# Attention core of a macaron block: PSUM divided as four score banks and three single maximum banks, values two groups behind, and the causal mask taken from extra rows and GpSimd

## The diff under test

- The eight PSUM banks are divided otherwise: three single banks for the maximum pass (also for the transposes of outputs and maxima), four for the scores in every step, one for the values as before. The two-bank units of the first maximum pass ("max two") stay.
- A unit of the maximum pass covers one half of the partitions and one bank; there are 38 units per step in place of 19, and `reduce_max` reads one bank.
- The values of a group are computed two groups behind, after its first uses and ahead of head 0's scores; the reads of the output bank move with them.
- The two mask matmuls per head and diagonal group of the scores are gone. Seven extra rows ("stairs", steps of 16 columns) stand in the operands, so the product itself is -1e30 where the key's step of 16 is behind the query's; the diagonal 128 columns use 61 rows and are a matmul of their own, and the remaining columns another with 54 rows. What is left inside the steps is set to 0 by GpSimd in `probs`, two instructions of two heads each per diagonal group, and the values of such a group wait for them.
- The stairs are loaded once into each of the four row slots by eight DMAs; the floor of `maxp` is set by GpSimd and no longer loaded.

```diff
-        ring_b, o_ps = bank[4:7], bank[7]
-        wide_b = ring_b + bank[2:4]
+        ring_a, ring_b, o_ps = bank[0:3], bank[3:7], bank[7]
...
+            def load_stairs(slot):
+                for c in range(2):
+                    for a in range(2):
+                        for j in range(2):
+                            sp.dma_start(rows[slot][a * RG + N_ROWS:a * RG + ROWS_DIAG, c, j, :].bitcast(F32),
+                                         stair_scr[c]).then_inc(rows_in[slot], 16)
...
             load_rows(0, slice(HALF, S))
+            load_stairs(0)
             load_rows(1)
+            load_stairs(1)
...
+            def mask_probs(s, u):
+                for i in range(2):
+                    pool.wait_ge(probs_done, (s * NG + u) * QH + 2 * (i + 1))
+                    block = probs[:, u % 3, 2 * i:2 * i + 2, 0:P]
+                    pool.affine_select(block, block, [[0, 2], [1, P]], ALU.is_ge, 0.0, base=0,
+                                       channel_multiplier=-1).then_inc(probs_masked, 1)
+            for s in range(NQ):
+                for u in DIAGONAL:
+                    mask_probs(s, u)
...
+            def max_bank(r, unit, slot):
+                chunks, js, a = unit
+                own = slice(a * RG, a * RG + ROW_MAX)
+                blocks = [(c, j) for c in chunks for j in js]
+                for i, (c, j) in enumerate(blocks):
+                    t, half, width, diag = chunk(*c)
+                    ins = pe.matmul(ring_a[r][:, i * width:(i + 1) * width],
+                                    rows[slot][own, 0, j, t * P:(t + 1) * P],
+                                    rows[slot][own, 1, j, half * HALF:half * HALF + width],
+                                    start=True, stop=not diag)
+                    for k in range(2 if diag else 0):
+                        ins = pe.matmul(ring_a[r][:, (i + 1) * width - P:(i + 1) * width],
+                                        steps[a * RG:(a + 1) * RG, k, :], mask[a * RG:(a + 1) * RG, k, :],
+                                        start=False, stop=k == 1)
+                return ins
...
                 width = (b + 1) * HALF - q0
                 ps, ago = bank_b(s, u, h)
...
-                own, j = slice(h % 2 * RG, h % 2 * RG + N_ROWS), h // 2
-                ins = pe.matmul(ps[:, 0:width], rows[slot][own, 1, j, kt * P:(kt + 1) * P],
-                                rows[slot][own, 0, j, q0:q0 + width], start=True, stop=not diag)
-                for k in range(2 if diag else 0):
-                    own = slice(h % 2 * RG, (h % 2 + 1) * RG)
-                    ins = pe.matmul(ps[:, 0:P], mask[own, k, :], steps[own, k, :], start=False, stop=k == 1)
+                atleast(pe, probs_done, s * (NG * QH) + (QH * u + h + 1 - ago))
+                j = h // 2
+                for first, last, n in ((0, P, ROWS_DIAG), (P, width, N_ROWS)) if diag else ((0, width, N_ROWS),):
+                    own = slice(h % 2 * RG, h % 2 * RG + n)
+                    if first < last:
+                        ins = pe.matmul(ps[:, first:last], rows[slot][own, 1, j, kt * P:(kt + 1) * P],
+                                        rows[slot][own, 0, j, q0 + first:q0 + last], start=True, stop=True)
                 ins.then_inc(ring_b_done, 1)
 
             def values(s, u):
-                pe.wait_ge(probs_done, s * (NG * QH) + QH * (u + 1))
+                if diag:
+                    turn = len(DIAGONAL) * (s + u // NG) + DIAGONAL.index(u % NG)
+                    pe.wait_ge(probs_masked, 2 * turn + 2)
+                else:
+                    pe.wait_ge(probs_done, s * (NG * QH) + QH * (u + 1))
...
-                        if h == QH - 1 and behind:
-                            if s == 0 and u == 1:
-                                pe.wait_ge(v_clipped, NT)
-                            values(s, u - 1)
+                        if h == V_PLACE and 0 <= group - BEHIND < NQ * NG:
+                            values(s, u - BEHIND)
```

More of the change, by code:

```diff
@@ L55 @@
 N_ROWS = ROW_MAX + PARTS
+STEP = 16
+N_STEPS = P // STEP - 1
+ROWS_DIAG = N_ROWS + N_STEPS
 RG = P // 2
@@ L88, with halves_of @@
 FIRST_UNITS = EARLY_UNITS + WIDE_UNITS + [(((4, 1),), (0, 1))] + LATE_UNITS
[L89 to L92, removed]
+assert len(FIRST_UNITS) == 20
+def halves_of(*units):
+    return [(chunks, js, a) for chunks, js in units for a in range(2)]
+WIDE = halves_of(*WIDE_UNITS)
+NARROW = halves_of(*LATE_UNITS, *EARLY_UNITS[1:])
+UNITS = halves_of((((0, 0), (4, 1)), (0, 1)))
+for i in range(0, len(NARROW), 2):
+    UNITS += WIDE[i:i + 2] + NARROW[i:i + 2]
+UNITS += WIDE[len(NARROW):]
+assert len(UNITS) == 38
 KEY_GROUPS = [(b, kt, max(b * HALF, kt * P), kt // HT == b) for b in range(2) for kt in range((b + 1) * HT)]
@@ L96 @@
 HALF_END = (HT - 1, NG - 1)
+DIAGONAL = [g for g in range(NG) if KEY_GROUPS[g][3]]
 LAG = 6
+BEHIND = 2
+V_PLACE = 0
 def groups_of(s):
@@ L107, in reduce_work @@
 def reduce_work(unit):
-    chunks, js = unit
-    return 2 * len(chunks) * len(js) * chunk(*chunks[0])[2] / 960 + 0.14
+    chunks, js, a = unit
+    return len(chunks) * len(js) * chunk(*chunks[0])[2] / 960 + 0.14
 def steps_of(s):
@@ L115, in steps_of @@
     if s < 0:
-        uses[0][0] = [("max", u) for u in FIRST_UNITS]
+        uses[0][0] = [("max two", u) for u in FIRST_UNITS]
         return uses
@@ L148, in steps_of @@
     return uses
-OUT_PLACE = {1: LAG + 2, 0: (LAG + HT + 2) % NG}
+OUT_PLACE = {1: LAG + 1 + BEHIND, 0: (LAG + HT + 1 + BEHIND) % NG}
 MAX_PLACE = 1
@@ L154 @@
 EARLY_FROM = 4
-WHILE_MOVED = 5
-MAX_BEHIND = 2
+WHILE_MOVED = 10
+MAX_BEHIND = 4
 def n_uses(s):
@@ L164, in use_base, with macaron_block @@
     return sum(n_uses(r) for r in range(-1, s))
-def macaron_block(nc, x_in, w_ffn, w_qkv, w_out, ln_w, ln_b, ident_in, steps_in, mask_in, floor_in,
+def macaron_block(nc, x_in, w_ffn, w_qkv, w_out, ln_w, ln_b, ident_in, steps_in, mask_in, stairs_in,
                   bias_q, bias_k, out):
@@ L256, in macaron_block @@
         v_ps = bank[4:6]
-        ring_b, o_ps = bank[4:7], bank[7]
-        wide_b = ring_b + bank[2:4]
-        proj_ps, attnT_ps = bank[4:6], bank[2:4]
-        lnT_ps[4] = [bank[i] for i in (6, 1, 7, 0)]
+        ring_a, ring_b, o_ps = bank[0:3], bank[3:7], bank[7]
+        proj_ps, attnT_ps = bank[4:6], bank[1:3]
+        lnT_ps[4] = [bank[i] for i in (6, 3, 7, 0)]
         qk_scr = nc.dram_tensor("qk_scr", (DT, 2, PARTS, P, S), F32, kind="Internal").ap()
@@ L267, in macaron_block @@
                     for i, n in enumerate((N_BIAS, N_BIAS + PARTS))]
+        stair_scr = nc.dram_tensor("stair_scr", (2, N_STEPS, S), F32, kind="Internal").ap()
         ident_loaded = sem("ident_loaded")
@@ L284, in macaron_block @@
         v_ones = sem("v_ones")
+        maxp_floor = sem("maxp_floor")
         ln_stats = sem("ln_stats")
@@ L324, in macaron_block @@
         probs_done = sem("probs_done")
+        probs_masked = sem("probs_masked")
         pv_done = sem("pv_done")
@@ L352, in wait_raw, with pair_a, bank_a @@
             eng.wait_ge(raw_in[(r0 + parity) % 2], (k + (r0 - (r0 + parity) % 2 + 2)) * 8)
-        def unit_a(s, k):
+        def pair_a(k):
+            return k % 2, 2
+        def bank_a(s, k):
             if s >= NQ - 1:
                 return 0, 1
-            return k % 2, 2
+            use = use_base(s) - use_base(0) + k
+            return use % RING, RING if use >= RING else use + 1
         def bank_b(s, u, h):
[L363 to L369, removed]
+            return ring_b[(QH * u + h) % len(ring_b)], len(ring_b)
         def lnT_bank(l, t):
@@ L385, in use_of @@
             raise ValueError(use)
-        constants = ((steps, steps_in), (mask, mask_in), (maxp, floor_in), (lnw, ln_w), (lnb, ln_b))
+        constants = ((steps, steps_in), (mask, mask_in), (lnw, ln_w), (lnb, ln_b))
         V_LEAD = len(v_ps)
+        n_stairs_dma = 8
         n_rows_dma = 2 * (len(Q_RUNS) + len(K_RUNS) + 2)
-        for kind in range(-1, NQ):
-            assert kind == NQ - 1 or n_uses(kind) % 2 == 0
         early = [use for place in steps_of(-1) for uses in place for use in uses][:EARLY]
@@ L437, in _ @@
                              src.rearrange("g a r j t -> (g a r j) t")).then_inc(bias_moved, 16)
+            sp.dma_start(stair_scr, stairs_in).then_inc(bias_moved, 16)
             load_ffn(0)
@@ L465, in _ @@
                     sp.wait_ge(qk_done, 2 * NT)
-                    sp.wait_ge(bias_moved, 2 * 16)
+                    sp.wait_ge(bias_moved, 3 * 16)
                     load_rows(0, slice(0, HALF), rows_early)
@@ L494, in _ @@
                     load_rows(s + 2)
+                    if s + 2 < SLOTS:
+                        load_stairs(s + 2)
             load_ffn(1)
@@ L527, in _ @@
             pool.memset(v_aug[:, :, :], 1.0).then_inc(v_ones, 1)
+            pool.memset(maxp[:, :, :, :, :], MASKED).then_inc(maxp_floor, 1)
             for l in range(1, 4):
@@ L683, in max_unit @@
                 return ins
```

(63 more changed lines are left out.)

## What the kernel has to compute

```
x = x + 0.5 * ffn(layernorm(x))            # x is 1024 tokens x 512, float32; ffn is silu(gate) * up, then down, 1376 wide
x = x + attention(layernorm(x))
x = x + 0.5 * ffn(layernorm(x))

attention(x):
  q, k, v = split(clip(x @ w_qkv.T, -8, 8))
  q, k = layernorm(q) * w + b, layernorm(k) * w + b
  32 heads of 16 channels
  scores = q @ k.T / 4 + slope[head] * (key - query),  -inf where key > query
  attn = softmax(scores) @ v ;  return attn @ w_out.T
```

## The kernel as it stood

| | |
|---|---|
| time, median of 3 | 780.42 us |
| profiled execution, its own time | 780.53 us |
| its span | 778.7 us |
| TensorE busy | 748.2 us (96%), 4792 matmuls |
| VectorE busy | 447.8 us (58%) |
| ScalarE busy | 357.3 us (46%) |
| GpSimd busy | 40.7 us (5%) |
| mean granted TensorE clock | 0.982 |

### One profiled run, no edit

How to read it: one execution, slowest core, us unless ns; L and a number is a source line. 1 busy time by engine, 2 the same in 40 slices (tenths; PEclk the granted TensorE clock), 3 DMA queues, 4 the chain that set the end, 5 groups by cost and what they waited for, 6 DMA issues and landing times.

```text
span 778.7 us, 12573 instructions
## 1 busy us (share of the span) xinstructions
PE 748.2 (96%) x4792; PEld 539.2 (69%) x4792; DVE 447.8 (58%) x617; ACT 357.3 (46%) x701; POOL 40.7 (5%) x73
## 2 busy tenths in 40 slices
PE   4999999999999987999999999998899999999998
PEld 3788887888888754555655555554488788888886
DVE  4734366544777568877677777760177543453443
ACT  3433224434166600566677676677624333333331
POOL 4100010000212120000000000000021000000000
PEclk9999999999999995899999999999999999999999
DMA  8222622222015572450441514001002223223241
GB/s 306 85 81 90 274 82 82 94 108 81 1 54 203 196 188 35 87 93 9 87 72 24 94 27 68 5 5 43 1 2 81 82 85 117 82 85 118 81 135 54
DMA packets 23870, 67.99 MB, mean 87 GB/s; under 512 B 3060, under 2 KB 12148, under 8 KB 23364
## 3 DMA queue, kind: packets, MB, share of 16 engines
q1 hardware_dynamic: 23824, 67.36, 29.9%
HBM read 56.60 MB, written 12.06 MB: 88 GB/s over the span
## 4 chain that ended last, share of the span: by engine, by line
PE 91%; DVE 4%; ACT 3%; DMA 1%; issue 1%; SPq 0%; ACTq 0%; DVEq 0%
PE ring_ps L546 13%; PE ring_ps L548 13%; PE ring_ps L547 12%; PE bank L736 9%; PE bank L721 9%; PE bank L546 7%; PE bank L547 7%; PE bank L548 7%; PE ring_ps L674 6%; PE bank L725 3%; DVE maxp L1125 3%; PE ring_ps L681 2%; ACT probs L914 1%; PE ring_ps L696 1%; PE bank L652 1%; DMA raw<-w_ffn 1%
## 5 line engine op out<-in xcount | busy, mean ns | idle before, releaser
L914 ACT ACTIVATE probs<-bank 128x512 f32<-128x512 f32 (+3 forms) x366 | 160.3, 496 | 114.9 <-PE bank L725 90.8
L1125 DVE TENSOR_REDUCE maxp<-ring_ps 128x2 f32<-128x1024 f32 (+4 forms) x153 | 171.1, 1158 | 53.8 <-PE ring_ps L681 28.0
L546 PE MATMUL ring_ps<-xnT_hi,gu_hi 128*128 128x512 f32 x352 | 140.0, 398 | 3.0 <-DVE xnT_lo L963 2.7
L548 PE MATMUL ring_ps<-xnT_hi,gu_lo 128*128 128x512 f32 x352 | 139.5, 396 | 0.0
L547 PE MATMUL ring_ps<-xnT_lo,gu_hi 128*128 128x512 f32 x352 | 139.3, 396 | 0.0
L721 PE MATMUL bank<-rows 54*128 54x512 f32 (+3 forms) x366 | 125.4, 412 | 1.6 <-ACT probs L914 1.4
L674 PE MATMUL ring_ps<-rows 52*128 52x512 f32 (+3 forms) x384 | 109.2, 451 | 7.4 <-DVE maxp L1125 7.3
L721 PEld LDWEIGHTS bank<-rows 54*128 54x128 f32 x366 | 60.5, 188 | 65.4 <-ACT probs L914 62.1
L1004 DVE TENSOR_TENSOR hid<-ring_ps,silu 128x512 f32<-128x512 f32 x44 | 30.4, 691 | 100.5 <-PE ring_ps L548 95.0
L839 ACT ACTIVATE hid_hi<-hid 128x512 fp32r<-128x512 f32 x44 | 27.8, 632 | 129.1 <-DVE hid L1004 129.1
L736 PE MATMUL bank<-probs,v_aug 128*32 128x512 f32 (+3 forms) x768 | 82.1, 499 | 3.4 <-ACT oT L898 2.1
(11 more groups left out here) (92 smaller groups left out, 872.7 us busy)
## 6 DMA issues: line engine op xcount, KB each, us to landing
raw<-w_ffn SPq DMA_DIRECT2D x44, 768.0 KB, 4.4
qk_scr<-parts SPq DMA_DIRECT2D x4, 2048.0 KB, 7.1
rows<-qk_scr SPq DMA_DIRECT2D x28, 256.0 KB
rows<-qk_scr SPq DMA_DIRECT2D x36, 128.0 KB
raw_qkv<-w_qkv SPq DMA_DIRECT2D x1, 3072.0 KB, 11.3
x_tok<-x SPq DMA_DIRECT2D x8, 256.0 KB, 5.6
y<-x_tok SPq DMA_DIRECT2D x8, 256.0 KB, 3.6
xn<-w_out SPq DMA_DIRECT2D x1, 1024.0 KB, 4.7
```

The costliest lines, as they stand in the source:

```text
L546: pe.matmul(dst, a_hi, b_hi, start=start, stop=False)
L548: return pe.matmul(dst, a_lo, b_hi, start=False, stop=stop)
L914: act.activation(probs[:, u % 3, h, 0:width], bank_b(s, u, h)[0][:, 0:width], ACT.Exp).then_inc(probs_done, 1)
L1125: dve.reduce_max(dst, src, AX_X).then_inc(ring_a_used, 1)
```

## Expected

The prediction took the limit to be the coupling of in-order engine streams through short rings, no single engine; a net 1.2 us saved in each of eight steps, 9 to 10 us, gave 771 us, range 759 to 783.

## On the chip

The kernel now needs 1.4% more time.

The changed kernel takes 791.97 us (median of 4 executions, 788.95 to 794.94) against 780.54 us (780.04 to 782.54) before: a ratio of 1.014, 95% interval 1.010 to 1.018. It is slower by 1.4%. The profiled execution after had 0.953, the one before 0.982.

A forecast was written before the change was run, and what follows sets the result against it.

The forecast's parts named there:

- The length of a step: Attention steps, roughly 304 to 545 us: one of the eight was said to take 26.6 us.
- the wait of 6.4 us per step for exponentials: TensorE's score weight loads: 43.4 us waiting for exponentials in 180 us, put at about 6.4 us per step.
- the ceiling by VectorE: Attention steps: extra reductions would bring VectorE to some 23 to 24 of 26.6 us, capping the gain.
- the rival of 27.5 us a step: One-bank units tie TensorE to VectorE twice as often; VectorE limits, kernel takes 787 us; slower overall given 0.17.
- The net gain per step: Attention steps: all savings less costs were expected to save 1.2 us per step, times eight, 9 to 10 us.
- The mask matmuls give 1.0 us per step net.: TensorE in attention steps: 64 mask matmuls removed save 1.5 us issue time, less about 0.5 us for 24 split score matmuls.
- The fourth score bank and the values two groups behind recover another 1 us.: Attention steps: these two should recover another 1 us of TensorE's 6.4 us wait for exponentials per step.
- 19 more reductions cost up to 2.7 us per step of VectorE.: Maximum pass: each half costs about 0.14 us fixed time, up to 2.7 us per step if it all showed.
- The stairs cost under 1 us.: The DMAs loading the stairs were said to cost under 1 us.
- GpSimd and the last step: GpSimd's selections have a group of slack; the last step loses its fifth bank and its masks, coming out even.

## Afterwards

### Why the prediction was wrong

The forecast was 771 us, range 759 to 783, 9 us faster; the kernel became 11 us slower, 792 us. It was added up from costs and savings per step, a net 1.2 us a step in each of eight equal steps. The step that failed is that TensorE's clock had no term in it: it was put at nothing, without a reason.

**The main cause: 68 us at 1.2 GHz in place of 27.** In both kernels TensorE's clock falls from 2.4 to 1.2 GHz at about 290 us, in the first maximum pass. Before, it is back at 318.0 us. After, it is back at 357.5 us, and the first two steps take 35.5 and 35.1 us in place of 27.0 and 31.6: 12.0 us, as much as the whole difference of the spans. (The 4.7 us lost ahead of them and the 4.8 gained behind them cancel.)

What 1.2 GHz costs in a step is seen inside single traces. In a run of the changed kernel with filler matmuls in the first pass the clock dipped for 6.8 us in a later step; that step took 33.9 us and the one behind it, with the same 290 matmuls, 30.8, which is 0.46 us lost per us. The changed kernel itself ran 10.2 us of its second step at 1.2 GHz and took 35.1 us for it, where the four steps behind it took 30.8 each: 0.42 per us. With more filler only 3.4 us of that second step were at 1.2 GHz, and it took 32.4 us. Whole executions agree, though in them time and clock only go together. The kernel before took about 781 us at a mean clock of 0.98 and about 792 us at 0.961; a us at 1.2 GHz takes half a us off the mean's sum, so 0.019 of 786 us means 2 x 14.9 = 30 us more at 1.2 GHz, and 11 us for 30 is 0.36 us lost per us. The changed kernel with mask matmuls added in the first groups took 785.6 us at 0.965 and 803.2 us at 0.936, which is 17.6 us for 46 us, 0.38. The changed kernel has 75.1 us at 1.2 GHz in its profile, 47.8 us more than before: at that price 17 to 18 us. With the 4 us that it loses ahead of the first step and about 5 us gained in the steps, that makes 16 to 17, against 12 measured.

**What is open in it.** How long the first step would take at 2.4 GHz no run shows. It took 8.5 us more, with 24.6 us more of it at 1.2 GHz. With the new banks alone, and the clock back at 322.4 us, it took 29.3 us, 2.3 more than before, so up to 2.3 of the 8.5 may belong to the banks at any clock. A direct test failed: with more filler matmuls the changed kernel's clock stayed up (0.983), but the filler itself stretched the first step to 39.9 us. Whether the change would be ahead at an equal clock is not shown either. Both kernels took 792 us, the one before at 0.961 and the changed one at 0.953, which at 0.36 us per us puts the change 4 to 5 us ahead; added up from the parts, 5 to 6 us gained in the steps and at the end stand against 4 lost ahead of the first step.

**What the sum left out was on the page.** The page of before shows one slice at half clock and one at a middle level right where the steps begin. The prediction treated the first steps as equal to the others.

**The length of a step.** It was put at 26.6 us, though the transposes of the maxima that it named itself, at 306.2 and 522.2 us, give 216 / 7 = 30.9. The slip entered the wait of 6.4 us per step for exponentials (7.7 in a step at 2.4 GHz), the ceiling by VectorE and the rival of 27.5 us a step. At 2.4 GHz a step took 31.5 us.

**The net gain per step** at 2.4 GHz was 0.7 us (31.5 to 30.8), where 1.2 had been forecast. So even with the clock as before, the sum would have given 5 to 6 us and not 9 to 10.

**"The mask matmuls give 1.0 us per step net."** Right in kind, a little small: with banks and values as changed, masks by matmul take 32.2 us a step, masks by stair rows and GpSimd 30.8, a gain of 1.4. With the old banks it is 35.1 to 33.7, again 1.4.

**"The fourth score bank and the values two groups behind recover another 1 us."** Not borne out. Together with the one-bank units, whose cost was forecast apart, and with masks by matmul, they cost 0.7 us per step; with the masks' 1.0 taken out, the forecast of 1.2 had them gain 0.2. Apart they are worse, and they depend on each other (us per step at 2.4 GHz, masks by matmul; the second row has the one-bank units too, whose own cost no run separates):

| | values one group behind, after the third head | two groups behind, ahead of the first |
|---|---|---|
| two pairs, three score banks | 31.5 | 35.1 |
| three single banks, four score banks | 33.0 | 32.2 |

With three score banks, values in front of the scores cost 3.6 us; with four they save 0.8 us. The wait that was to shrink did so by 0.7 us: in the four steps at 2.4 GHz score loads waited 27.8 us for exponentials in place of 30.8, 7.0 in place of 7.7 a step. ScalarE waited as long for the scores as before, 39.8 us in place of 37.9: the waits behind the masks became waits behind the scores.

**"19 more reductions cost up to 2.7 us per step of VectorE."** Right as the ceiling that it was called, and half of it came. A reduction of 512 elements took 684 ns and one of 1024 took 1222, so a half has 0.146 us of fixed time, where 0.14 had been worked out. In the four steps at 2.4 GHz VectorE was busy 24.7 us a step in place of 23.4, 1.3 us more: reductions that follow each other overlap part of it, and before, five of 1.22 us took 5.34 us in a row. At 24.7 of 30.8 us VectorE was no limit. The strongest way to the other side, a kernel bound by VectorE at 787 us, came near in time and was wrong in its mechanism.

**"The stairs cost under 1 us."** The first maximum pass waits 2.23 us for them. With the wait moved to the first scores the nine reductions behind it started 14.7 us after the first one of the pass in place of 16.8, 2.1 us earlier, and the kernel took 795.12 us all the same.

**GpSimd and the last step** went as forecast or better: TensorE waited 3.2 us in 180 for the selections, and the end, from the last copy of the maxima to the first output transpose, was 1.0 us shorter (35.2 in place of 36.2 us), although 6.8 us of it ran at 1.2 GHz.

**Which part lengthens the slow stretch** is not settled. Time at 1.2 GHz in the profiled executions, from 290 us, and later (the last two rows with stair rows, the others with masks by matmul):

| kernel | first stretch, us | later, us | mean clock of its executions |
|---|---|---|---|
| before | 27.3 | 0 | 0.961 to 0.982 |
| before, filler matmuls in the first pass | 3.4 | 30.7 | 0.957 to 1.000 |
| banks alone | 30.7 | 0 | 0.964 to 0.981 |
| values alone | 30.7 | 47.8 | 0.952 to 0.954 |
| banks and values | 64.9 | 3.4 | 0.955 to 0.972 |
| values and stair rows | 51.2 | 47.7 | 0.930 to 0.941 |
| all | 68.3 | 6.8 | 0.946 to 0.954 |

Each of these kernels with the values in front spends more than 65 us there in its profiled execution, and none with the values in their old place does. Undoing the masks, the banks or the stairs' wait did not bring the clock back; the banks alone did not lose it. So in the first steps the values' place goes with the loss where the new banks are there too (64.9 us, and 30.7 for the banks alone) or the stair rows (51.2). But each row rests on one profiled execution, and the mean clocks overlap: the kernel before at 0.961 had about 60 us at 1.2 GHz, the one with banks and values at 0.972 about 45. The values alone lost the time at the end of the attention and not in the first steps, and there that kernel and the one with stair rows have three score banks in the last step, where the kernel before has five. Why the values' place should keep the clock down no run shows, and the whole change with the values put back alone was not tried.

The Trainium skill, "TensorE: Matmul & The Clock Gate", section "What's actually happening", says that the gate follows how busy TensorE has recently been. By that rule the fall in the gaps of the first pass agrees with the traces, and so does the filler, which carried the clock from there to 306 us. What the profile calls busy is not that measure, though, since it models the ends of matmuls: from 320 to 355 us it shows 34.96 of 35 us busy at 0.50.

### What to carry to other kernels

Before summing terms, look at the clock's row where the change acts: if it falls there in the kernel before, how long it stays down is an outcome of its own, which can outweigh everything saved per step (12.0 us lost in two steps here, 0.7 saved in each step behind them); time the steps at full clock and the stretch at half clock apart. Undo the parts of a change in combination and not only singly: here the place of the values cost 3.6 us a step with three score banks and saved 0.8 with four. And compute a step's length from two markers of the trace before using it as a ceiling.

### What the hardware showed that was not expected

- A TensorE shown busy almost without a gap can stay at 1.2 GHz for over 35 us (34.96 of 35 us busy at a clock of 0.50, in a stretch of 68.3 us at that clock), while the same kernel in its later steps is shown busy 19.82 of 20 us and keeps 2.4 GHz.
- Identical instructions differed by up to 38 us from one execution to the next, with their mean clock (793.21 us at 0.989 and 831.16 us at 0.936 for the changed kernel with more filler; 785.57 us at 0.965 and 803.19 us at 0.936 with mask matmuls added); three of eight executions of the kernel before on one chip took 792 us at 0.961 in place of 781.
- 27 us at 1.2 GHz cost the kernel before only 2 to 5 us, since most of that stretch waits for VectorE (busy 25.07 of 30 us from 290 to 320 us); inside a step of the changed kernel the price was 0.46 us per us, and over whole executions 0.36 to 0.38.
- Cutting reductions of 1024 elements into halves of 512 added 1.3 us of VectorE's busy time per step for 19 more instructions, half of what the durations of single ones (1222 and 684 ns) would give.
